# A decoder layer whose engines follow orders of their own, with smaller first groups and two sets of mixing and query buffers

### What does this kernel compute?

```python
x = x + rwkv_mixing(layernorm(x))       # k, v, r projections of x mixed with the token before; a scan over tokens; wo
x = x + cross_attention(layernorm(x))   # 16 heads of 8; 77 context rows of 96 per batch; softmax; Wo
x = x + moe(layernorm(x))               # 8 experts, all evaluated: relu(x W1 + b1) W2 + b2, F = 512
# gates of the experts: alpha-entmax (alpha 1.5) of the router's 8 logits
# mixing, with w = -exp(time_decay), u = time_first:
#   out_t = (e1 * num + e2 * v) / (e1 * den + e2), num and den carried from token to token
```

### Which lines change?

`plan()` and its ticks go. `PLACES` gives each kind of step its places in the list of each of the five engines. On TensorE the first `hidden` step comes at place 57, right behind the `turn2` of batch 1 at 55 and before the mixing of the fourth chunk (76). Mixing and attention of later batches stand between the expert steps. The experts' groups are now of 2, 2, 4, 4 and 4 batches, the mixing's eight chunks of two batches each. The mixing's tiles, the queries' parts and the query stack have two sets. The key and query parts are written to HBM in the order in which the stack's 96 rows read them, in two transfers, and come back in one. The masks of all batches are made once and read from HBM. The column order of Wq and Wk is permuted to fit.

```diff
@@ -12,28 +12,18 @@
 
 P = 128
 B, T, C = 16, 128, 128
-SIZES = (4, 4, 4, 4)
+SIZES = (2, 2, 4, 4, 4)
 G = len(SIZES)
 START = [sum(SIZES[:g]) for g in range(G)]
-CHUNKS = (2, 2, 4, 4, 4)
+CHUNKS = (2,) * 8
 CSTART = [sum(CHUNKS[:c]) for c in range(len(CHUNKS))]
-GB = max(SIZES + CHUNKS)
-
...
-ATTEND_AT = (32, 36, 48, 52, 67, 71, 75, 79, 99, 103, 107, 111, 131, 135, 139, 143)
-EXPERTS_AT = (71, 103, 135, 167)
+GB = max(SIZES)
+CB = max(CHUNKS)
...
-KEYS_IN, QUERIES_IN = 16 * (3 + 1), 16 * 3
+KEYS_IN, KEYS_OUT, QUERIES_OUT = 16 * 2, 16 * 2, 16 * 2
...
-def plan():
-
-    steps, at = [], {}
-    for t in range(EXPERTS_AT[-1] + EXPERT_TICKS):
-        tick = [("split", j) for j in range(2 * E) if t == SPLIT_AT[j]]
-        for g in range(G):
-            tick += expert_steps(g, t - EXPERTS_AT[g])
-            for b in range(SIZES[g]):
-                tick += attention_steps(g, b, t - ATTEND_AT[START[g] + b])
-        for c in range(len(CHUNKS)):
-            tick += mixing_steps(c, t - MIX_AT[c])
-        steps += sorted(tick, key=order)
-        at.update({st: t + order(st) / 10 for st in tick})
-    return steps, at
...
+PLACES = {
+    "sync": {
+        "load": (0, 1, 3, 4, 7, 9, 13, 14, 16, 17, 19, 20, 23, 24, 26, 28),
+        "keys": (2, 6, 10, 22, 27, 32, 34, 38, 41, 45, 47, 52, 56, 58, 60, 65),
+        "stack": (5, 8, 15, 25, 29, 33, 35, 40, 42, 46, 49, 53, 57, 59, 61, 66),
+        "query": (11, 18, 30, 36, 43, 50, 54, 62),
+        "ask": (12, 21, 31, 37, 44, 51, 55, 64),
+        "store": (39, 48, 63, 67, 68),
+    },
...
+    "tensor": {
+        "turn0": (0, 7, 14, 76, 120, 204, 319, 369),
+        "key": (1, 8, 15, 82, 122, 220, 324, 374),
+        "value": (2, 9, 16, 103, 134, 276, 328, 375),
+        "receptance": (3, 10, 17, 108, 138, 287, 334, 379),
+        "context": (4, 5, 11, 48, 53, 115, 125, 199, 206, 291, 316, 363, 416, 448, 463, 491),
+        "mixed": (6, 20, 72, 172, 212, 352, 385, 450),
+        "turn1": (12, 36, 106, 189, 239, 361, 404, 479),
+        "query": (13, 39, 109, 193, 244, 364, 407, 482),
...
+        "turn2": (46, 55, 111, 124, 192, 210, 263, 295, 339, 378, 431, 469, 509, 535, 569, 593),
+        "hidden": (57, 58, 59, 61, 63, 67, 77, 79, 85, 89, 93, 100, 105, 110, 117, 118, 127, 133, 137, 142, 145, 147,
...
+        "down": (60, 62, 64, 74, 78, 81, 86, 92, 99, 104, 112, 114, 126, 129, 132, 136, 141, 143, 146, 150, 158, 159,
...
+        "gated": (119, 121, 123, 149, 186, 191, 197, 215, 221, 243, 270, 281, 297, 310, 327, 345, 359, 381, 397, 417,
...
+def program(engine):
+
+
+    at = {}
+    for kind, places in PLACES[engine].items():
+        at.update({place: st for place, st in zip(places, instances(kind)) if place is not None})
+    return [at[place] for place in sorted(at)]
 
 
...
+    orders = {engine: program(engine) for engine in PLACES}
     nth = {}
...
+    for engine, steps in orders.items():
+        seen = {}
+        for st in steps:
+            seen[st[0]] = seen.get(st[0], 0) + 1
+            nth[engine, st] = seen[st[0]]
+    shared = {st: i for i, st in enumerate(s for s in orders["tensor"] if s[0] in SHARED)}
...
-        xn_mix = sb("xn_mix", [P, max(CHUNKS), C])
+        xn_mix = sb("xn_mix", [P, 2, CB, C])
         xn_attend = sb("xn_attend", [P, 2, C])
-        xT1 = sb("xT1", [P, NPAD])
-        xT2 = sb("xT2", [P, N])
+        xT1_2 = sb("xT1", [P, 2, NPAD])
+        xT2_2 = sb("xT2", [P, 2, NC])
         xT3 = sb("xT3", [P, N])
         x_hi = sb("x_hi", [P, 2, N], F32R)
         x_lo = sb("x_lo", [P, 2, N], F32R)
 
...
-        q_parts = sb("q_parts", [P, 2, N], F32R)
-        q_hi, q_lo = q_parts[:, 0, :], q_parts[:, 1, :]
-
-
-        q_stack = sb("q_stack", [KS, NQ, N], F32R)
+        k_sb_2 = sb("k_sb", [P, 2, NPAD])
...
+        q_parts = sb("q_parts", [P, 2, 2, NC], F32R)
+
+
+        q_stack = sb("q_stack", [KS, 2, NQ, NC], F32R)
         k_stack = sb("k_stack", [KS, 2, NQ, SQ], F32R)
...
+        mask_spill = nc.dram_tensor("mask_spill", (1, B * M), F32, kind="Internal").ap()
+        k_spill = nc.dram_tensor("k_spill", (B, 3 * HC, NQ * SQ), F32, kind="Internal").ap()
+        q_spill = nc.dram_tensor("q_spill", (len(CHUNKS), 3 * P * NC), F32, kind="Internal").ap()
...
+                if st == ("keys", 0, 0):
+                    sp.wait_ge(mask_ready, 1)
+                    sp.dma_start(mask_spill, masks.bitcast(F32)).then_inc(mask_out, 16)
                 if st[0] == "keys":
-                    i = nth[st] - 1
+                    i = START[st[1]] + st[2]
+                    parts = k_spill[i].rearrange("(h p) (q n) -> (p q) h n", h=3, q=NQ)
+                    sp.wait_ge(k_lo_ready, i + 1)
+                    sp.dma_start(parts[:, 0:2, :], k_parts[:, :, :].bitcast(F32)).then_inc(k_out, 16)
+                    sp.dma_start(parts[:, 2, :], k_hi.bitcast(F32)).then_inc(k_out, 16)
+                if st[0] == "stack":
+                    i = START[st[1]] + st[2]
                     dst = k_stack[:, i % 2, :, :].bitcast(F32)
 
                     if i >= 2:
                         sp.wait_ge(scores_full, NQ * (i - 1))
-                    sp.wait_ge(k_lo_ready, i + 1)
-                    sp.dma_start(k_spill[i].rearrange("h c n -> c h n"), k_parts[:, :, :].bitcast(F32))\
-                        .then_inc(k_out, 16)
-                    sp.wait_ge(k_out, 16 * (i + 1))
-                    for n, h in enumerate((0, 1, 0)):
-                        sp.dma_start(dst[n * HC:(n + 1) * HC, :, :],
-                                     k_spill[i, h].rearrange("(q p) n -> p q n", p=HC)).then_inc(k_in[i % 2], 16)
-
-                    wait_moved(sp, ("context", st[1], st[2]))
+                    if i == 0:
+                        sp.wait_ge(mask_out, 16)
                     sp.dma_start(dst[3 * HC:KS, :, :].rearrange("p q (h m) -> p (q h) m", m=M),
-                                 mask_row[3 * HC:KS, i % 2:i % 2 + 1, :].bitcast(F32)
+                                 mask_spill[:, i * M:(i + 1) * M].rearrange("p (o m) -> p o m", o=1)
                                  .broadcast_to([1, NQ * QH, M])).then_inc(k_in[i % 2], 16)
+                    sp.wait_ge(k_out, KEYS_OUT * (i + 1))
+                    sp.dma_start(dst[0:3 * HC, :, :], k_spill[i].rearrange("r (q n) -> r q n", q=NQ))\
+                        .then_inc(k_in[i % 2], 16)
                 if st[0] == "query":
                     c, n = st[1], ctok(st[1])
-
-                    if c >= 1:
-                        sp.wait_ge(scores_full, NQ * CSTART[c])
+                    parts = q_spill[c, 0:3 * P * n].rearrange("(h c n) -> c h n", h=3, n=n)
                     wait_moved(sp, st)
-                    sp.dma_start(q_spill[c, :, :, 0:n].rearrange("h c n -> c h n"), q_parts[:, :, 0:n].bitcast(F32))\
-                        .then_inc(q_out, 16)
-                    sp.wait_ge(q_out, 16 * (c + 1))
-                    for k, h in enumerate((0, 0, 1)):
-                        sp.dma_start(q_stack[k * HC:(k + 1) * HC, :, 0:n].bitcast(F32),
-                                     q_spill[c, h, :, 0:n].rearrange("(q p) n -> p q n", p=HC)).then_inc(q_in, 16)
-                if st[0] == "gated" and st[2] == E - 1:
-                    wait_moved(sp, st)
+                    sp.dma_start(parts[:, 0:3:2, :], q_parts[:, c % 2, :, 0:n].bitcast(F32)).then_inc(q_out, 16)
+                    sp.dma_start(parts[:, 1, :], q_parts[:, c % 2, 0, 0:n].bitcast(F32)).then_inc(q_out, 16)
+                if st[0] == "ask":
+                    c, n = st[1], ctok(st[1])
+
+                    if c >= 2:
+                        sp.wait_ge(scores_full, NQ * CSTART[c - 1])
+                    sp.wait_ge(q_out, QUERIES_OUT * (c + 1))
+                    sp.dma_start(q_stack[0:3 * HC, c % 2, :, 0:n].bitcast(F32),
+                                 q_spill[c, 0:3 * P * n].rearrange("(r q n) -> r q n", q=NQ, n=n)).then_inc(q_in, 16)
+                if st[0] == "store":
+                    wait_moved(sp, ("gated", st[1], E - 1))
                     at = slice(START[st[1]], START[st[1]] + SIZES[st[1]])
                     sp.dma_start(out[:, at, :], resid[:, at, :]).then_inc(stored, 16)
...
             def key(st):
                 g = st[1]
                 wait_full(act, st)
 
-                if g >= 1:
-                    act.wait_ge(mixing_read, g)
-                moved(nc.scalar.activation(now(k_sb[:, 0:npad(g)]), by_batch(shared_bank(st)[:, 0:ctok(g)]),
+                if g >= 2:
+                    act.wait_ge(mixing_read, g - 1)
+                moved(nc.scalar.activation(now(k_sb_2[:, g % 2, 0:npad(g)]), by_batch(shared_bank(st)[:, 0:ctok(g)]),
                                            ACT.Copy), st)
 
...
                 if s == 0:
-                    pe.wait_ge(hi_ready, START[g] + SIZES[g])
-                    pe.wait_ge(lo_ready, START[g] + SIZES[g])
+                    for b in range(SIZES[g]):
+                        wait_moved(pe, ("turn", 2, g, b))
...
```

(118 more changed lines are left out.)

253 lines of the change are left out of this document (163 added, 90 removed), and 38 rows, old and new, of the table PLACES.

### What did one profiled run look like?

The page is one execution under the profiler, slowest core; times in us unless marked ns, Lnnn a source line. Parts: engine busy times, 40 slices in busy tenths (PEclk is TensorE's granted clock), DMA queues, the critical chain, the costliest instruction groups (busy, mean ns, idle before and its releaser), DMA issues.

```text
span 463.9 us, 6434 instructions
## 1 busy us (share of the span) xinstructions
PE 380.1 (82%) x1926; PEld 304.5 (66%) x1926; DVE 292.5 (63%) x700; ACT 284.3 (61%) x552; POOL 260.6 (56%) x266
## 2 busy tenths in 40 slices
PE   2352595289688899969989899897999999899995
PEld 1241464169446788857668788685888887677773
DVE  4886649585536968675999786759565555711112
ACT  1332354134114878667669787766788887788983
POOL 2655225614311685567755955866555576778873
PEclk9757587555558989999999999989899999999998
DMA  8153212420250210004222300052222000000000
GB/s 241 42 158 100 61 39 69 139 80 23 85 139 27 69 50 21 1 0 114 70 70 69 92 1 2 1 140 77 62 69 65 1 1 2 1 23 1 0 1 23
DMA packets 19444, 25.89 MB, mean 56 GB/s; under 512 B 2322, under 2 KB 14322, under 8 KB 19410
## 3 DMA queue, kind: packets, MB, share of 16 engines
q1 hardware_dynamic: 19410, 25.48, 19.2%
HBM read 17.20 MB, written 8.19 MB: 55 GB/s over the span
## 4 chain that ended last, share of the span: by engine, by line
PE 46%; DVE 17%; POOL 17%; issue 10%; DMA 5%; ACT 3%; SPq 1%; POOLq 0%; DVEq 0%; ACTq 0%
POOL hid_lo L507 13%; PE bank_o L1147 6%; PE bank_y L1203 3%; DVE xn_mix L808 3%; PE bank_m L1130 3%; PE bank_y L1205 3%; PE bank_y L1204 3%; PE bank_z L1188 3%; PE bank_z L1189 3%; PE bank_z L1190 3%; PE bank_m L1075 3%; PE bank_m L1076 3%; PE bank_s L1122 2%; PE bank_m L1102 2%; PE bank_m L1066 2%
## 5 line engine op out<-in xcount | busy, mean ns | idle before, releaser
L507 POOL TENSOR_TENSOR hid_lo<-hid,hid_hi 128x512 fp32r<-128x512 f32 x128 | 167.3, 1310 | 94.3 <-ACT hid L722 92.3
L718 ACT ACTIVATE hid_hi<-bank_z,pk 128x512 fp32r<-128x512 f32 x128 | 88.1, 688 | 36.6 <-PE bank_z L1190 33.9
L722 ACT ACTIVATE hid<-bank_z,pk 128x512 f32<-128x512 f32 x128 | 87.3, 682 | 2.2 <-POOL hid_lo L507 2.2
L1203 PE MATMUL bank_y<-hid_hi,w_lo 128*128 128x512 f32 x128 | 59.4, 464 | 12.2 <-ACT yT L735 6.7
L1039 DVE SCALAR_TENSOR_TENSOR resid<-bank_m,gates,resid 128x128 f32<-128x128 f32 x128 | 35.8, 342 | 49.6 <-PE bank_m L1216 49.4
L1147 PEld LDWEIGHTS bank_o<-vbd,probT 128*128 128x128 f32 x384 | 57.9, 213 | 8.6 <-issue 3.0
L1188 PE MATMUL bank_z<-x_hi,w_lo 128*128 128x512 f32 x128 | 56.0, 438 | 0.0
L1147 PE MATMUL bank_o<-vbd,probT 128*128 128x36 f32 x384 | 54.3, 284 | 1.0 <-DVE heads L970 1.0
L951 DVE TENSOR_REDUCE smax<-bank_s 128x4 f32<-128x308 f32 x64 | 30.1, 471 | 36.3 <-PE bank_s L1122 36.1
L1205 PE MATMUL bank_y<-hid_lo,w_hi 128*128 128x512 f32 x128 | 51.6, 403 | 0.0
L1204 PE MATMUL bank_y<-hid_hi,w_hi 128*128 128x512 f32 x128 | 51.5, 402 | 0.0
(11 more groups left out here) (124 smaller groups left out, 733.7 us busy)
## 6 DMA issues: line engine op xcount, KB each, us to landing
k_stack<-k_spill SPq DMA_DIRECT2D x48, 154.0 KB, 3.0
k_spill<-k_parts SPq DMA_DIRECT2D x16, 308.0 KB, 2.7
w_raw<-w SPq DMA_DIRECT2D x16, 256.0 KB, 2.9
q_stack<-q_spill SPq DMA_DIRECT2D x9, 256.0 KB, 4.3
q_spill<-q_parts SPq DMA_DIRECT2D x3, 512.0 KB, 2.7
out<-resid SPq DMA_DIRECT2D x4, 256.0 KB, 2.6
resid<-x SPq DMA_DIRECT2D x3, 256.0 KB, 6.1
q_stack<-q_spill SPq DMA_DIRECT2D x6, 128.0 KB, 2.4
```

The costliest lines, as they stand in the source:

```text
L507: nc.gpsimd.tensor_tensor(hid_lo[:, i % HIDS, 0:n], hid[:, i % HS, 0:n], hid_hi[:, i % HIDS, 0:n].bitcast(F32), ALU.subtract).then_inc(hid ...
L718: nc.scalar.activation(hid_hi[:, i % HIDS, 0:n], z, ACT.Relu, bias=bias)
L722: nc.scalar.activation(hid[:, i % HS, 0:n], z, ACT.Relu, bias=bias).then_inc(hid_ready, 1)
L1203: mm(y, w2_lo[:, at], hi, start=(s % FT == 0), stop=False)
```

### What were the times without the change?

| what | value |
|---|---|
| median of two runs | 467.36 us |
| the profiled execution | 465.64 us |
| its span | 463.9 us |
| busy: PE / DVE / ACT / POOL | 380.1 / 292.5 / 284.3 / 260.6 us |
| start of the first expert's matmul | 147.46 us |
| PE idle before 160 us, for DVE's normed input of the mixing | 29.7 us in 5 waits |
| PE idle before 160 us, for the queries' transfer | 13.1 us in 2 waits |
| ACT busy in 0 to 90 us, by windows | 7.99 + 9.65 + 11.76 us |

### What was predicted before the run?

From the experts' start, the expert slots with the later batches set the pace, reckoned by ACT's (ScalarE's) busy share. Start at 90 us plus 271 us of ACT work at 79%, 343 us, gave 433 us, 8 in 10 between 405 and 459.

### Faster or slower?

The changed kernel takes 421.65 us (median of 11 runs) against 465.55 us before (10 runs). The profiled execution took 423.39 us, with a span of 421.6 us.

The account below looks back on a forecast made before the run.

Parts of the forecast that it names:

- the idle first part: Until 147 us no expert runs and ACT is busy 46.68 us; this idle stretch is what the change can win.
- start of the experts: First expert matmul at about 90 us, some 55 us earlier, as the first group needs two batches instead of four.
- the early start alone: From the experts' start on, ACT's remaining 271 us at the old 75% take 361 us, the end at 451.
- little work was added: On ACT, 11 us more for slots of 256 columns and about 5 us for smaller mixing chunks.
- The half slot: A 256-column expert slot costs ACT about 2 x 0.43 us, against 0.688 + 0.682 us for a full one.
- the density afterwards: After the experts start, ACT's share rises from 75% to 79%, with later attention and mixing spread among the slots: 343 us.
- the work left: ACT's work remaining after 90 us: 284 - 29 + 16 = 271 us.
- the sum's form: Whole kernel: experts' start at about 90 us plus ACT's remaining 271 us at a 79% share, the end near 433.

### Why the prediction came out right in its number and wrong in its main step

The prediction was 433 us, in a range of 405 to 459; measured were 421.65 us against 465.55 us. The direction and the range held. The prediction took the gain from two sources: the experts begin early, in the idle first part of the kernel, which it called what the change can win, and ScalarE is denser from there on. Its sum was "start of the experts, plus ScalarE's remaining work at a share". At the old share of 75% the early start alone gave 451 us in it, 16 us less than the 467 us before, and a share of 79% gave another 18 us.

**Right: there was idle time to win, and little work was added.** ACT's busy time went from 284.3 to 290.2 us, less than the 16 us expected. A slot computes and adds in a quarter of one expert's hidden layer for a group of four batches, a half slot for a group of two. The half slot was priced too low: from a 308-column activation at 460 ns the two activations were put at 0.86 us, and they took 483 + 487 = 970 ns. 64 half slots in place of 32 full ones are thus 64 x 0.97 - 32 x 1.37 = 18 us by durations, not 11. Busy time grew by less, as it counts overlapping instructions once: one right behind another, full activations start 0.57 us apart and half ones 0.35 us. By these distances, an estimate, the half slots add 64 x 0.70 - 32 x 1.14 = 8 us. The columns are the start and the duration, first of the kernel before, then of the kernel after:

```profile
323.81 0.68 ACT L718 ACTIVATE hid_hi<-bank_z,pk 128x512 fp32r<-128x512 f32 x1
324.38 0.69 ACT L722 ACTIVATE hid<-bank_z,pk 128x512 f32<-128x512 f32 x1
...
171.69 0.46 ACT L795 ACTIVATE hid_hi<-bank_z,pk 128x256 fp32r<-128x256 f32 x1
172.04 0.47 ACT L799 ACTIVATE hid<-bank_z,pk 128x256 f32<-128x256 f32 x1
```

**Mis-sized: the start of the experts.** It was put at 90 us and came at 77.7 us, 70 us earlier than the 147.46 us before. The first part of the kernel was shortened too: the first two batches' normed tiles came at 64 and 76 us in place of 82 and 96.

**Mis-sized: the density afterwards, and the work left.** ACT's share from the first expert matmul on was to rise from 75% to 79%. It was 261.54 / 343.9 = 76%. The work left was put at 271 us and was 261.54 us. These two errors cancelled by luck: 271 / 0.79 = 343 us was predicted, 343.9 us came. What stays is the 12 us by which the start came earlier: 90 + 343 us against 77.7 + 343.9 us.

**Wrong: that the idle first part is what the change can win, by groups of two that let the experts begin early.** With groups of 2, 2, 4, 4, 4 alone in the old kernel and its old plan, the experts began at 98.78 us, 49 us earlier, and the kernel took 472.4 us, no less than the 467.65 us of the kernel before beside it (ratio 1.012). With the whole change but groups of four, the experts began at 145.64 us, as before, and it took 435.5 us. The step that failed is the sum's form: it takes the share as given and lets every microsecond of an earlier start move the end. With the small groups alone the share fell with the earlier start, from 75% to (295.7 - 31.8) / (470.2 - 99) = 71%. The old plan gave each half slot a full tick, and the slots of batches 4 to 7 came 25 us later than before, at 266.4 us in place of 241.6. An early start moves the end only if the lists of all engines let the later batches' mixing, attention and slots follow sooner. With the new orders it did: there the groups of two took the ratio to the kernel before from 0.934 to 0.899, about 16 us, as much as the prediction's sum gave the early start. The denser mix, which it expected too, was real: in the kernel with groups of four, whose experts start where they did before, ACT's share from 147 us on was 79% in place of 75%. With that and 12 us less of ACT's work left at 147 us, 32 us were won there without an earlier start, where the sum had 18 us.

**The main cause is the order of the steps on the engines.** With the same buffers, chunks, transfers and groups of four, the new orders took 435.5 us and the old plan 476.2 us. The old plan there was not tuned for eight chunks: TensorE waited 30.8 us for the queries' transfers, against 13.1 us in the kernel before. So the 41 us are the order's worth against this plan, not in general; without the 18 us that these waits grew by, an estimate, it would still be some 23 us. On top of the order, groups of two give the 16 us named above, in the ratios 0.934 and 0.899, whose intervals don't touch. Structure alone was no gain: 476.2 us against 468.0 us of the kernel before. Three further runs undid one piece each of the kernel after, and none changed it: the waits of one set of query buffers gave 419.4 us, three stack loads of 32 rows 423.2 us, and the stack's load asked for right behind its write 421.4 us. Mixing buffers and chunks of two were not undone alone in the new order, as its lists interleave chunks that one set of buffers could not hold. So the new order is shown to give its gain with this structure, and what it would give with the old buffers is not shown.

The order acts in the crowded middle. Here are the windows of all engines from 147 to 345 us, of the kernel before, then of the kernel with the new orders and groups of four, then of the same with the old plan (PE, PEld, DVE, ACT, POOL, PEclk, DMA share, GB/s):

```profile
147.00:345.00 198.00, 181.57 (x1033) 150.76 (x1032) 150.09 (x353) 144.20 (x281) 125.27 (x118) 0.97 0.19 52
```

```profile
147.00:345.00 198.00, 194.63 (x1130) 166.01 (x1129) 139.69 (x360) 154.96 (x323) 133.04 (x134) 0.98 0.22 65
```

```profile
147.00:345.00 198.00, 170.59 (x965) 144.23 (x963) 131.97 (x347) 134.93 (x278) 117.71 (x126) 0.93 0.19 57
```

With the new orders TensorE issues 1130 matmuls in place of 1033 and 965, and ACT is busy 155 us in place of 144 and 135, at a granted clock of 0.98 against 0.97 and 0.93. 80 slots are done in place of 70 and 64, so the tail of slots that nothing fills any more is shorter. The last two kernels had done the same ACT work by 147 us, 54.5 us each, so their difference of 41 us arises behind that point. Beside the kernel before, part of the 32 us is a lead: it had done 46.7 us of ACT work and 19 of the 64 turns of attention (four heads of a batch each) by 147 us, against 54.5 us and 24 turns. The first group's 32 slots then took 75 us beside 12 turns, where they had taken 94 us beside 16, and the third group's 66 us in place of 74. The old plan with the new structure had the same lead and lost it again.

TensorE, and not GpSimd or the time to issue, makes up the chain (76% in place of 46%). Each engine takes its list in order, so a step placed too early holds back ready steps behind it on an engine, and then on the others that wait for them: with only the attention of later batches and the mixing of two chunks placed earlier in the old list, TensorE waited 30.8 us for the queries, and 61 slots were done by 345 us in place of 70. The Trainium skill, in "TensorE: Matmul & The Clock Gate", section "Architectural detail: the array is 16× 32×32, not 1× 128×128", calls the queues of ACT and DVE "strict FIFO". No run here tests that rule apart from its effect.

**Open: which feature of the order it is.** Two were tried by themselves in the kernel before. The attention of the later batches spread evenly over the expert slots made it 3.8% slower (484.9 us), with the queries' transfers late: 30.8 us of waits for them in place of 13.1. A slot's down matmuls behind the next hidden ones took POOL from 17% of the chain to 3%, and the kernel took 471.7 us, no less than the 467.3 us beside it (ratio 1.003 to 1.022). The gain is thus shown for the order as a whole; neither of these two gives it alone, and how it divides is not shown.

### What carries over to other kernels?

An earlier start of a stage is not a saving by itself: ask what in each engine's list comes sooner at the end because of it, and test it with the old order kept. Where engines are busy 60 to 80% and wait for each other in turn, the order of their lists can be worth 9% (435.5 us against 476.2 us here), while a second set of query buffers or a smaller number of transfers may be worth nothing. A releaser's share of the chain is not its price: moving the down matmuls back took 14 points of the chain away from GpSimd, and the time did not fall.

### What did the runs show of the hardware?

The granted clock of the stretch from 90 to 147 us was higher where expert slots ran in it: 0.53 in the kernel before and 0.62 in the one with the new orders and groups of four, both almost without slots there, and 0.93 in the kernel after, at full speed (2.4 GHz) for most of it. PE was busy 46.06, 50.56 and 51.83 of the 57 us. A faster clock for the attention beside the slots may thus be part of what the half slots give, but no run parts it from the rest, and it is not enough by itself: with the small groups alone in the old kernel the clock was 0.73 from 99 to 147 us, and the time did not fall.

A matmul of 256 columns costs TensorE about half of one of 512 at the same clock, each with a weight load of its own. In the timeline of the kernel after, at 78 us (clock 1.2 GHz) and at 172 us (2.4 GHz), the first column is the start:

```profile
78.09 0.41 PE L1268 MATMUL bank_z<-x_lo,w_hi 128*128 128x256 f32 x1
78.31 0.41 PE L1269 MATMUL bank_z<-x_hi,w_hi 128*128 128x256 f32 x1
78.52 0.41 PE L1267 MATMUL bank_z<-x_hi,w_lo 128*128 128x256 f32 x1
...
172.75 0.28 PE L1267 MATMUL bank_z<-x_hi,w_lo 128*128 128x256 f32 x1
172.86 0.28 PE L1268 MATMUL bank_z<-x_lo,w_hi 128*128 128x256 f32 x1
172.98 0.28 PE L1269 MATMUL bank_z<-x_hi,w_hi 128*128 128x256 f32 x1
```

The starts are 0.21 to 0.22 us apart at the lower clock and 0.11 to 0.12 us at the higher. Those of 512 columns in the kernel before, at 320 us, were 0.23 us apart:

```profile
319.99 0.40 PE L1188 MATMUL bank_z<-x_hi,w_lo 128*128 128x512 f32 x1
320.22 0.39 PE L1189 MATMUL bank_z<-x_lo,w_hi 128*128 128x512 f32 x1
320.45 0.40 PE L1190 MATMUL bank_z<-x_hi,w_hi 128*128 128x512 f32 x1
```

The Trainium skill, in "TensorE: Matmul & The Clock Gate", section "Wait — 56ns, not 53.3ns?", puts the distance of back-to-back starts at the columns over 2.4 GHz plus about 2.5 ns when warm, and at the columns over the clock alone when cold. By estimates from that rule 512 columns are 216 ns and 256 are 109 ns warm, and 256 are 213 ns cold. The trace agrees at the lower clock; at the higher one it shows about 7% more, 0.23 and 0.12 us, and the measurement decides.
